# Another static order of the projection and scan loop of a Mamba-2 block, with two buffers for two tiles

**Profiler page.** One profiled execution on the slowest core, in us unless ns is written; L12 is line 12 of the kernel. 1 busy time (PEld: TensorE's weight loads), 2 busy tenths in 40 slices (PEclk: granted clock), 3 DMA queues, 4 the chain that ended last, 5 costly groups with the idle time before them and its releaser, 6 DMA issues. The chain is left out here.

```text
span 3688.6 us, 60265 instructions
## 1 busy us (share of the span) xinstructions
PE 3211.0 (87%) x21120; PEld 2599.5 (70%) x21120; DVE 2565.5 (70%) x5450; ACT 1601.7 (43%) x2940; POOL 1610.9 (44%) x1556
## 2 busy tenths in 40 slices
PE   4888888988888898888889888888959999999999
PEld 3566666666666666666666666666659999999999
DVE  4677777777777777777787777677746555565554
ACT  2445444444544544444445444545443333333333
POOL 1455544444444444544444544444473323333233
PEclk7999999999999999999999999999979999999999
DMA  2222221222122222222222222222220000000000
GB/s 69 76 73 73 83 76 59 74 73 66 57 80 70 66 74 67 64 67 77 65 62 77 76 59 61 69 79 76 65 109 7 13 13 7 13 7 13 7 13 7
DMA packets 204361, 206.84 MB, mean 56 GB/s; under 512 B 21760, under 2 KB 160704, under 8 KB 203296
## 3 DMA queue, kind: packets, MB, share of 16 engines
q1 hardware_dynamic: 204064, 202.95, 18.4%
HBM read 187.69 MB, written 15.20 MB: 55 GB/s over the span
## 5 line engine op out<-in xcount | busy, mean ns | idle before, releaser
L1629 POOL TENSOR_TENSOR z_t<-z_t,x_t 128x512 f32<-128x512 f32 x256 | 328.0, 1281 | 929.2 <-DVE x_t L1249 929.2
L1267 DVE SCALAR_TENSOR_TENSOR x_t<-bank,cw,x_t 128x511 f32<-128x511 f32 (+2 forms) x768 | 571.6, 744 | 51.1 <-ACT x_t L873 40.8
L1751 POOL TENSOR_TENSOR hid_lo<-hid,hid_hi 128x256 fp32r<-128x256 f32 x384 | 283.8, 739 | 641.4 <-ACT hid_hi L1008 641.4
L592 PE MATMUL bank<-wout,z_t 128*128 128x256 f32 x2048 | 496.2, 386 | 2.6 <-POOL z_t L1629 2.6
L592 PEld LDWEIGHTS bank<-wout,z_t 128*128 128x128 f32 x2048 | 399.9, 195 | 85.6 <-issue 4.1
L750 PE MATMUL bank<-h_hi,wgu_hi 128*128 128x256 f32 x1536 | 444.0, 289 | 9.2 <-issue 9.2
L751 PE MATMUL bank<-h_lo,wgu_hi 128*128 128x256 f32 x1536 | 437.9, 285 | 0.0
L752 PE MATMUL bank<-h_hi,wgu_lo 128*128 128x256 f32 x1536 | 436.4, 284 | 0.0
L1249 DVE SCALAR_TENSOR_TENSOR x_t<-x_t,dcol,bank 128x128 f32<-128x128 f32 x1024 | 286.1, 341 | 204.4 <-PE bank L559 204.4
L559 PEld LDWEIGHTS bank<-mix,dtx 128*64 128x64 f32 x4096 | 231.3, 142 | 262.4 <-issue 183.5
L1498 DVE TENSOR_TENSOR hid<-hid,bank 128x256 f32<-128x256 f32 x384 | 161.6, 421 | 360.8 <-PE bank L752 310.4
(11 more groups left out here) (214 smaller groups left out, 7580.0 us busy)
## 6 DMA issues: line engine op xcount, KB each, us to landing
grow<-exp_cs SPq DMA_DIRECT2D x448, 128.0 KB, 3.4
wx_raw<-in_w_in SPq DMA_DIRECT2D x64, 512.0 KB, 4.1
wz_raw<-in_w_in SPq DMA_DIRECT2D x64, 512.0 KB, 3.9
wout<-w_out_norm SPq DMA_DIRECT2D x56, 512.0 KB, 3.3
wgu_raw<-in_wgu SPq DMA_DIRECT2D x4, 1536.0 KB, 14.5
x_ln<-in_x SPq DMA_DIRECT2D x8, 512.0 KB, 5.0
wout<-in_w_out SPq DMA_DIRECT2D x8, 512.0 KB, 3.5
rows_m<-cs_parts SPq DMA_DIRECT2D x256, 6.0 KB
```

The costliest lines, as they stand in the source:

```text
L592: mm = pe.matmul(bacc[c // 2][:, (c % 2) * DM:(c % 2 + 1) * DM], z_t[:, k % 2, i, c * P:(c + 1) * P], wout[:, k % 2, i, :], start=(g == 0 ...
L1267: v.scalar_tensor_tensor(out=at[:, shift:SUP], in0=bp[:, 0:SUP - shift], scalar=cw[:, GT * g + i, HALO - shift:HALO - shift + 1], in1=at[: ...
L1629: pool.tensor_tensor(z_t[:, k % 2, :, at], z_t[:, k % 2, :, at], x_t[:, k % 2, :, at], ALU.mult).then_inc(p_gate, 1)
L1751: pool.tensor_tensor(hid_lo[:, m % HIDS, :], hid[:, m % 3, :], hid_hi[:, m % HIDS, :].bitcast(F32), ALU.subtract).then_inc(ff_lo, 1)
```

**Old kernel.**

| What | Before |
|---|---|
| measured time, median of 3 | 3690.61 us (3687.8 to 3694.72) |
| the profiled execution: its own time | 3691.13 us |
| its span in the trace | 3688.6 us |
| TensorE (PE) busy over the span | 3211.0 us (87%) |
| VectorE (DVE) busy | 2565.5 us (70%) |
| ScalarE (ACT) busy | 1601.7 us (43%) |
| GpSimd (POOL) busy | 1610.9 us (44%) |
| mean granted TensorE clock | 0.97 of full |

**Reference program.**

```python
h = _layernorm(x) * (1 + ca) + sa
zxbcdt = h @ W_in                      # z: 4096, x: 4096, B and C: 128 each, dt: 64 columns
xbc = silu(causal_conv1d(xbc, conv_w, conv_b))
dt = softplus(dt + dt_bias)
# _ssd, per chunk of 128 tokens and head
dA_cs = cumsum(dt * A)
dtx = dt[..., None] * x
L = exp(where(mask, dA_cs[i] - dA_cs[j], -inf))
Y = einsum('bcign,bcjgn,bcijgh,bcjghp->bcighp', Cm, Bm, L, dtx)
states = einsum('bcjgn,bcjgh,bcjghp->bcghpn', Bm, decay, dtx)
prev = scan(chunk_decay * prev + states)
Y = Y + einsum('bcign,bcghpn,bcigh->bcighp', Cm, prevs, exp(dA_cs))
# behind it
yg = (Y + D * x) * silu(z)
yn = yg * rsqrt(mean(yg * yg) + EPS) * norm_w
x = x + ga * (yn @ W_out)
x = x + gb * ffn(layernorm(x) * (1 + cb) + sb)
```

**Patch.** The four loops are written anew: each iteration holds the same steps, in another order on each engine, and partly shifted by one or two iterations (steps outside the range return at once). The x tile 0 of the next group goes to the end of the iteration, `turn_x` runs up to two chunks ahead, and between a step and the one that needs its result stand other steps than before. The multiplication that makes `dtx_dec` is a step of its own (`decayed`, semaphore `d_dec`). `mix` and `sq_acc` have two buffers, so that `mixed` waits for the matmuls of two chunks back and no longer for those of the last chunk. The z tiles have one semaphore pair for each of their two banks. The preparing steps are in a different order and hang at other chunks; on VectorE the tables of before and late in a chunk have become one. At the start, the matmuls of the two gate rows come after the B and C projection of block 0 (their banks are `row_banks`), and their 16 VectorE steps (`gate_rows`) come in between the first steps of the loop. The rest of the diff, not shown, is the range tests, renamed semaphores, and the order of a few DMA issues.

```diff
-PE_STEPS = ["ht0", "ht1", "dt", "b", "c", "gram", "cs", "last", "bt", "pt0", "pt1", "ct"]
+PE_STEPS = ["ht0", "ht1", "dt", "b", "c", "gram", "bt", "cs", "last", "ct", "pt0", "pt1"]
 DVE_STEPS = ["st0", "st1", "st2", "st3", "ag0", "ag1", "ag2", "ag3", "ve", "xh", "h0", "h1", "raw", "abs", "edge", "u", "zz", "den",
-             "rec", "b0", "b1", "b2", "c0", "c1", "c2", "gram", "dt", "da", "floor", "cs", "lg0", "lg1", "hi", "pa0", "r", "mid",
-             "pa1", "pa2", "dtdec", "t0", "t1"]
-ACT_STEPS = ["hh0", "hh1", "ex", "rawb", "tb", "rawc", "tc", "sb", "sc", "ln", "decays", "bt", "ecs"]
+             "b0", "b1", "b2", "c0", "c1", "c2", "gram", "rec", "dt", "da", "floor", "cs", "hi", "pa0", "r", "lg0", "lg1", "mid",
+             "pa1", "pa2", "t0", "dtdec", "t1"]
+ACT_STEPS = ["hh0", "hh1", "ex", "rawb", "tb", "rawc", "tc", "sb", "sc", "ln", "bt", "ecs", "decays"]
...
-        mix = sb("mix", [P, 2, GT * P])
+        mix = sb("mix", [P, 2, 2, GT * P])
-        sq_acc = sb("sq_acc", [P, SUP])
+        sq_acc = sb("sq_acc", [P, 2, SUP])
...
+        row_banks = [bt_, bi, bacc[0], bacc[1]]
...
@@ TensorE: program @@
             def x_tile(k, i):
...
-                        pe.wait_ge(a_sz, GT * (k - 1) + 3)
+                        pe.wait_ge(a_szp, 2 * k)
             def z_tile(k, i):
                 dst = (bp, bs, bp, bs)[i]
+                pe.wait_ge(p_lz, k + 1)
                 if i == 0:
-                    pe.wait_ge(p_lz, k + 1)
                     pe.wait_ge(d_cv, HALO * GT * (k + 1))
                 elif i == 1:
                     free_s(CH * k - 1)
+                elif i == 2:
+                    pe.wait_ge(a_szp, 2 * k + 1)
                 else:
-                    pe.wait_ge(a_sz, GT * k + i - 1)
-                six(dst[:, :], wz_hi, wz_lo, k // NGRP, i).then_inc(z_mm, 1)
+                    pe.wait_ge(a_szs, 2 * k + 1)
+                six(dst[:, :], wz_hi, wz_lo, k // NGRP, i).then_inc((zp_mm, zs_mm)[i % 2], 1)
...
             def turn_x(n):
...
-                    pe.wait_ge(d_dx, n + passed(n))
+                    pe.wait_ge(d_dx, n)
+                    pe.wait_ge(d_dec, passed(n))
...
             def slot_end(n):
...
-                now = {8: "ht0", 9: "ht1", 10: "dt", 12: "b", 13: "c", 16: "gram", 17: "cs", 18: "last", 20: "bt", 21: "pt0",
-                       22: "pt1", 24: "ct"}
-                if u in now and sc + 1 < NSUP or u == 4 and sc > 0:
+                now = {8: "ht0", 9: "ht1", 10: "dt", 12: "b", 13: "c", 16: "gram", 17: "bt", 20: "cs", 21: "last", 22: "ct",
+                       24: "pt0", 25: "pt1"}
+                if u in now and sc + 1 < NSUP or u == 5 and sc > 0:
...
+                if name == "c":
+                    gate_rows()
...
+            for k in range(-3, NIT + 2):
+                n = CH * k
+                differences(n + 1)
+                state_out(n + 1)
+                slot_end(n)
+                x_tile(k + 1, 1)
+                project(n - 1)
+                state_in(n + 1)
+                chunk_out(n + 1)
+                differences(n + 2)
+                slot_end(n + 1)
+                x_tile(k + 1, 2)
+                turn_x(n + 3)
+                project(n)
+                state_out(n + 2)
+                state_in(n + 2)
+                differences(n + 3)
+                chunk_out(n + 2)
+                project(n + 1)
+                x_tile(k + 1, 3)
+                slot_end(n + 2)
+                state_out(n + 3)
+                differences(n + 4)
+                project(n + 2)
+                state_in(n + 3)
+                chunk_out(n + 3)
+                z_tile(k + 1, 0)
+                z_tile(k + 1, 1)
+                state_out(n + 4)
+                turn_x(n + 4)
+                z_tile(k + 1, 2)
+                turn_x(n + 5)
+                z_tile(k + 1, 3)
+                chunk_out(n + 4)
+                x_tile(k + 2, 0)
+                state_in(n + 4)
+                turn_x(n + 6)
...
@@ ScalarE: program @@
             def slot(n):
...
+                now = {9: ["hh0"], 10: ["hh1"], 12: ["ex", "rawb", "tb"], 13: ["rawc", "tc"], 17: ["bt"], 22: ["ecs", "decays"]}
...
+            for k in range(-3, NIT + 2):
+                n = CH * k
+                silu_z(k, 3)
+                tap(k + 1, 0)
+                grown(n + 1, 0)
+                square(k - 1, 0)
+                grown(n + 1, 1)
+                square(k - 1, 1)
+                slot(n)
+                tap(k + 1, 1)
+                outs(k, 1)
+                square(k - 1, 2)
+                grown(n + 2, 0)
+                slot(n + 1)
+                grown(n + 2, 1)
+                tap(k + 1, 2)
+                grown(n + 3, 0)
+                grown(n + 3, 1)
+                silu_x(k + 1, 0)
+                tap(k + 1, 3)
+                slot(n + 2)
+                grown(n + 4, 0)
+                grown(n + 4, 1)
+                square(k - 1, 3)
+                silu_x(k + 1, 2)
+                silu_x(k + 1, 1)
+                silu_x(k + 1, 3)
+                silu_z(k + 1, 0)
+                if k > -2:
+                silu_z(k + 1, 1)
+                silu_z(k + 1, 2)
+                silu_bc(k)
+                wz_high(k + 2)
+                outs(k + 1, 0)
...
@@ VectorE: program @@
             def mixed(n, q):
...
-                if q == 0 and n > 0:
-                    v.wait_ge(y_mm, n)
-                v.tensor_tensor(four(mix[:, q, :]), four(bu[q][:, :]),
+                if n >= 2:
+                    v.wait_ge(y_mm, n - 1)
+                v.tensor_tensor(four(mix[:, n % 2, q, :]), four(bu[q][:, :]),
...
             def slot(n):

+                if n == -CH:
+                    gate_rows(0)
+                    gate_rows(1)
+                elif n in (1 - CH, 2 - CH):
+                    gate_rows(n + CH + 1)
...
-                now = {4: ("st0", "ve"), 6: ("xh", "xh"), 9: ("h0", "h0"), 10: ("h1", "h1"), 11: ("raw", "abs"), 12: ("edge", "edge"),
-                       17: ("gram", "floor"), 18: ("cs", "cs"), 19: ("lg0", "lg1"), 20: ("hi", "r"), 21: ("mid", "dtdec"),
-                       22: ("t0", "t0"), 23: ("t1", "t1")}
+                now = {2: ("st0", "st3"), 4: ("ag0", "ve"), 6: ("xh", "xh"), 8: ("h0", "h0"), 9: ("h1", "h1"), 10: ("raw", "edge"),
+                       12: ("u", "den"), 13: ("b0", "b2"), 14: ("c0", "c2"), 16: ("gram", "rec"), 18: ("dt", "floor"),
+                       20: ("cs", "r"), 21: ("lg0", "mid"), 22: ("pa1", "pa2"), 24: ("t0", "dtdec"), 25: ("t1", "t1")}
...
-                late = {13: ("u", "b2"), 14: ("c0", "c2")}
...
+            for k in range(-3, NIT + 1):
+                n = CH * k
+                turned(n + 2)
+                mixed(n + 2, 0)
+                conv(k + 1, 2, 0)
+                mixed(n + 2, 1)
+                scaled_out(n + 2)
+                conv(k + 1, 2, 1)
+                decayed(n + 3)
+                state_sum(n + 2)
+                conv(k + 1, 2, 2)
+                y_of(n + 2)
+                mixed(n + 3, 0)
+                turned(n + 3)
+                mixed(n + 3, 1)
+                slot(n + 2)
+                conv(k + 1, 3, 0)
+                scaled_out(n + 3)
+                conv(k + 1, 3, 1)
+                conv(k + 1, 3, 2)
+                state_sum(n + 3)
+                mixed(n + 4, 0)
+                y_of(n + 3)
+                mixed(n + 4, 1)
+                scaled_out(n + 4)
+                decayed(n + 4)
+                turned(n + 4)
+                decayed(n + 5)
+                turned(n + 5)
+                y_of(n + 4)
+                conv(k + 2, 0, 0)
+                state_sum(n + 4)
+                conv(k + 2, 0, 1)
+                decayed(n + 6)
+                conv(k + 2, 0, 2)
+                slot(n + 4)
+                mixed(n + 5, 0)
+                scaled_out(n + 5)
+                mixed(n + 5, 1)
+                conv(k + 2, 1, 0)
+                conv(k + 2, 1, 1)
+                state_sum(n + 5)
+                conv(k + 2, 1, 2)
+                y_of(n + 5)
+                slot(n + 5)
...
@@ GpSimd: program @@
             def add_square(k, i):
 
+                if not 0 <= k < NIT:
+                    return
                 j = GT * k + i
+                sc = k // NGRP
+                acc = sq_acc[:, sc % 2, :]
+                pool.wait_ge(a_sq, j + 1)
                 if k % NGRP == 0 and i == 0:
-                    return
-                pool.wait_ge(a_sq, j + 1)
-                if k % NGRP == 0 and i == 1:
-                    if k > 0:
-                        pool.wait_ge(ss_mm, k // NGRP)
-                    pool.tensor_tensor(sq_acc[:, :], sq_tile[:, 0, :], sq_tile[:, 1, :], ALU.add).then_inc(p_sq, 2)
+                    if sc >= 2:
+                        pool.wait_ge(ss_mm, sc - 1)
+                    pool.tensor_copy(acc, sq_tile[:, 0, :]).then_inc(p_sq, 1)
                 else:
                     pool.wait_ge(p_sq, j)
```

(149 more changed lines are left out.)

231 lines of the change are left out of this document (72 added, 159 removed).

**Effect.** The kernel now needs 3.5% less time.

The kernel after takes 3559.69 us (median of 4 runs, 3552.17 to 3563.45), beside 3689.2 us before (4 runs, 3683.92 to 3694.72). The ratio is 0.9646, with a 95% interval of 0.9624 to 0.9669, so it is 3.5% or 129.5 us faster. The profiled execution's span went from 3688.6 to 3561.6 us, 127.0 us less.

The account below looks back on a forecast made before the run. TensorE was taken as the engine nearest its limit, late only for VectorE. From 3690.6 us, 157 us of loop waits and 12 at the start gave 3521, raised to 3540 us for meshing; range 3465 to 3640.

Parts of the forecast that it names:

- 12 us from the start: Before the loop: gate-row matmuls (8.76 us) and most of 11.13 us behind them leave the path; 12 us saved.
- 19 us were put back: Allowance for four fixed orders that must mesh, where a new wait is easily made: 3521 raised to 3540 us.
- no arithmetic goes: Whole loop: no arithmetic leaves it; the change can win only idle time, and a little at the start.
- The conv wait: TensorE's wait for the conv: stays largely, 120 of 142.3 us, as x tile 1 follows x tile 0 by about one conv chain.
- The transposes': TensorE's transposes, now up to two chunks ahead: their wait for VectorE shrinks from 59.9 to 10 us.
- the state outputs' terms: TensorE's state outputs: more matmuls between result and use shrink their wait for VectorE from 58.1 to 20 us.
- the chunk's output: TensorE's wait for the scaled output, from preparing blocks now cut smaller and placed elsewhere: half of 92.0 us, 45, stays.
- The second mix buffer: VectorE's mix multiplications: a second buffer takes one wait from VectorE; no separate size given.
- The other side: Projection soon behind GpSimd's gating: new waits outweigh removed ones by 0.5 us per iteration, giving 3711 us; slower's chance 0.08.

**Why the prediction was near in its sum and wrong in its terms.**

**The main cause.** The kernel became 129.5 us faster (3689.2 to 3559.69 us) because TensorE, the fullest engine, stands less often before a VectorE result with ready matmuls behind it in its list. In the loop its waits fell from 352 to 215 us. Putting a chunk's output matmuls ahead of z tile 0, in the kernel before and alone, took it from 3686.2 to 3603.1 us. Putting z tile 3 between the two transpose groups as well took it to 3561.8 us. The new start (gate rows behind the B and C projection of block 0, their VectorE steps between the first conv steps) on top gave 3542.1 us. Those three carry more than the whole gain, and what else the change holds costs 17.6 us net. In the middle of the loop it is even: against the kernel with the two swaps it saves 13.4 us of waits over six blocks, and its matmuls are busy 8.8 us longer.

**The direction and the size.** The forecast was 3540 us in a range of 3465 to 3640. Its sum was 3521, from waits of TensorE for VectorE falling from 352 to 195 us in the loop and 12 us from the start, and 19 us were put back for four orders that must mesh. The waits fell to 214.7 us and the start gave 14.4 us (with the old start put back, the kernel took 3574.1 us). These two make 152 us, and the time fell by 129.5. So some 22 us of what left the waits did not arrive; TensorE's longer busy time is 5 of them. The 19 us put back had no row behind them, and that they stand near these 22 is luck. That no arithmetic goes held for the change as a whole: the busy times of TensorE moved by 5 us and of VectorE by 10.

**The conv wait was mis-sized, and it is the largest term.** This is the wait of the projection matmuls for VectorE's conv steps. The prediction kept 120 of its 142.3 us, arguing that x tile 1 follows x tile 0 closely. Measured, 39.6 us stayed. x tile 1 does wait, but only 0.7 us in a plain iteration. The prediction had named the right move, z tile 0 with a chunk's output matmuls ahead of it, and gave it almost no weight. The timeline of TensorE in one plain iteration of the kernel before has its size: z tile 0 (L454) waits 1.33 us, and the output matmuls behind it (L559) take 1.0 us.

```profile
2500.24 0.47 PE L454 MATMUL bank<-h_hi,wz_hi 128*128 128x512 f32 x1 [1.33 <-DVE x_t L1267]
...
2501.78 1.09 PE L559 MATMUL bank<-mix,dtx 128*64 128x128 f32 x16
2502.80 0.50 PE L454 MATMUL bank<-h_hi,wz_hi 128*128 128x512 f32 x1
```

The output matmuls were ready: put ahead of z tile 0, their own wait did not grow (92.0 us before, 89.8 then). The move alone cut the conv wait by 64.6 us, and undoing it in the kernel after put the wait back to 112.9 us and the time up by 58 us.

**The transposes' and the state outputs' terms were too hopeful.** Transposes were to fall to 10 us and fell to 36.3; state outputs were to fall to 20 us and stand at 65.7. With the two swaps alone the transposes' wait is gone from the list, so the new order is worse for them than the old one with z tile 3 moved. The state output needs two results, the last chunk's output and the updated state. For the first chunk of a group the new VectorE list puts the output first and the state update behind a conv step, and the wait is now for the state update (27.9 us, and 37.8 for the copy that starts a new state). So it changed its releaser and hardly its size; that the list is the cause is argued from it and was not tried alone. The misses of the terms cancel: the conv wait came out 80 us smaller than forecast, these two 26 and 46 larger, the chunk's output 4 larger, and rows that were not forecast hold 24. So a waiting time near the forecast, 215 against 195 us, was luck in good part.

**The preparing steps.** Half of the 92.0 us wait of the chunk's output was to go by cutting the long VectorE pieces. The wait did fall to 49.3 us, and still nothing was gained by it: the preparing adds 27.9 us to a block before and 27.1 after. With the two swaps and the old places it adds 27.0 (310.0 us for a middle block, 8 x 35.38 for eight plain iterations). A 5.6 us wait became waits of 2.2, 1.6 and 0.7 us in the same iteration, and behind the 2.2 us wait the granted clock was 0.50, so that eight matmuls took 3.10 us instead of 1.89. The prediction counted the wait that goes and not those that come in its place.

**The second mix buffer.** It was said to take one wait from VectorE. The kernel before had no such wait: its mix multiplications stood idle 1.4 us in all, and for ScalarE. With one buffer the new kernel took 3561.65 us, 2 us more, within the spread, and VectorE waited 12.1 us for it.

**The other side.** The prediction could end slower if the projection of a chunk, which now stands soon behind GpSimd's gating of it, had to wait for it. That didn't happen: in the trace after, TensorE waits for it 2.6 us, once, as before.

**Order against speed.** The Trainium skill says in "Perfetto Trace Analysis", "Optimization Strategies", that when the matmul engine idles for others, those that block the critical path are to be optimized. Here the blocking engine did not get faster (VectorE 27.60 us of work in a plain iteration, 27.50 with the swaps), and 124 us went all the same by the order on the waiting engine. The Trainium skill's page "TensorE: Matmul & The Clock Gate", "Step-by-step: what each phase is for", says that matmuls stay in program order. The traces agree: 1.0 us of ready output matmuls stood behind z tile 0 through its 1.33 us wait, until the list itself was changed.

**What stays open.** The first swap gave 83 us where the conv wait fell by 64.6. Of the rest, 3 us are in the other waits and 12 in TensorE's busy time (3211.0 to 3199.0 us); why the same matmuls take less or more time by their order was not tried. Nor was it tried which of the remaining changes cost the 17.6 us against the kernel with two swaps and the new start. By the traces they are lost in the first block and at the end of the loop, and not in the middle.

**What to carry to other kernels.**

On the engine that bounds a loop, go through one plain iteration and put against each wait the length of the ready work that stands right behind it: the smaller of the two, times the iterations, is an estimate of what a swap is worth. Here it gave 64 and 31 us, and 83 and 41 were measured. Try these swaps one at a time before rewriting the lists of all engines: two of them gave 124 us here, and the full rewrite less than these and the start together. When long pieces on another engine are cut up, count the length of the whole block and not the one wait that vanishes, since short waits at other steps can cost as much.

**What the runs showed that was not expected.**

ScalarE's new order puts Silu steps between Exp steps. The page's instruction count of ScalarE rose by 135, from 2940 to 3075, and its busy time by 188 us. These are its function table loads in the kernel before and after (count, busy us, mean ns).

```profile
L902 ACT ACT_TABLE_LOAD x64 | 82.1, 1283 | 1.1
...
L886 ACT ACT_TABLE_LOAD x50 | 64.2, 1283 | 0.9
```

```profile
L935 ACT ACT_TABLE_LOAD x128 | 164.2, 1283 | 2.3
L912 ACT ACT_TABLE_LOAD x121 | 155.2, 1283 | 2.1
```

L902 and L935 are the Silu of x, L886 and L912 the Exp. These two lines hold 114 loads before and 249 after, 135 more at 1283 ns each, which is 173 us of ScalarE time. In a plain iteration ScalarE is busy 21.04 us of 35.35 and TensorE doesn't wait for it, so it seems to cost little there; in the preparing iterations the state input waits up to 1.8 us for a Silu of z, 12.2 us in all. Whether the loads have a part in the 17.6 us by which the kernel after is slower than the one before with two swaps and the new start wasn't tried.

After some waits TensorE also runs slower for a while. In the kernel before, the 4.68 us behind a 5.57 us wait of the chunk's output show a mean granted clock of 0.66 (it is 0.50 at first, the lower of the two levels, 1.2 GHz), and the 16 output matmuls took 1.98 us there instead of 1.09.

```profile
1236.11 1.98 PE L559 MATMUL bank<-mix,dtx 128*64 128x128 f32 x16 [5.57 <-DVE bank L1225]
```

```profile
1236.11:1240.79 4.68, 4.68 (x27) 3.71 (x28) 4.64 (x11) 1.60 (x3) 1.02 (x1) 0.66 0.19 57
1240.79:1245.00 4.21, 4.21 (x24) 3.47 (x23) 4.11 (x6) 1.74 (x3) 1.49 (x2) 1.00 0.42 125
```

This wait so costs more than its own length: the same matmuls lose 0.9 us behind it. A shorter one does it too. In the kernel after, the granted clock is 0.50 behind the 2.20 us wait of the iteration with the B conv steps, and eight matmuls of the output projection (L609) take 3.10 us instead of 1.89.

```profile
1477.78 1.11 PE L523 MATMUL bank<-ident_sb,x_t 128*128 128x128 f32 x4 [2.20 <-DVE dtx L1228]
1478.68 3.10 PE L609 MATMUL bank<-wout,z_t 128*128 128x256 f32 x8
```

```profile
1477.70:1479.00 1.30, 1.22 (x5) 1.23 (x6) 1.30 (x4) 0.00 (x0) 0.00 (x0) 0.50 0.00 0
```

So the 5.6 us wait and the 2.2 us wait each cost a stretch at the lower clock: both iterations have a mean granted clock of 0.96.
